# Expert layer, attention, expert layer on one core: the last combine split over VectorE, ScalarE and GpSimd

### What does this kernel compute?

```python
x = x + 0.5 * ffn(layernorm(x), ...)      # 8 experts, the best 2 of each token
x = x + attention(layernorm(x), ...)      # 16 heads of 8
x = x + 0.5 * ffn(layernorm(x), ...)
# ffn: sum over the token's 2 best experts of weight * ((silu(h @ Wg) * (h @ Wi)) @ Wo)
```

### Which lines change?

VectorE keeps one operation per tile, the first row. ScalarE multiplies the second row by its weight in place in `y_all`. GpSimd waits for four tiles of both, adds the four scaled second rows to `x_sb` in one operation of 128 x 512, and raises `combined` once per group.

```diff
@@ sync_program
             for i in range(4):
-                sp.wait_ge(q.combined, 4 * i + 4)
+                sp.wait_ge(q.combined, i + 1)
                 sp.dma_start(out.rearrange("(n p) d -> p n d", p=P)[:, 4 * i:4 * i + 4, :],
                              x_sb[:, 4 * i:4 * i + 4, :]).then_inc(stored_out, 16)
@@ gpsimd_program
+            q = ffn[1]
+            for i in range(GROUPS):
+                pool.wait_ge(q.half, 4 * i + 4)
+                pool.wait_ge(scaled, 4 * i + 4)
+                pool.tensor_tensor(out=x_sb[:, 4 * i:4 * i + 4, :], in0=x_sb[:, 4 * i:4 * i + 4, :],
+                                   in1=y_all[:, 4 * i:4 * i + 4, 1, :], op=ALU.add).then_inc(q.combined, 1)
@@ scalar_program
+            q = ffn[1]
+            for n in range(TILES):
+                act.wait_ge(q.gathered[n // 4], 32)
+                act.activation(y_all[:, n, 1, :], y_all[:, n, 1, :], ACT.Copy, scale=wts[:, n, 1:2]).then_inc(scaled, 1)
@@ vector_program
             q = ffn[1]
             for n in range(TILES):
-                for k in range(2):
-                    combine(dve, 1, n, 2, n // 4, k)
+                dve.wait_ge(q.gathered[n // 4], 32)
+                dve.scalar_tensor_tensor(out=x_sb[:, n, :], in0=y_all[:, n, 0, :], scalar=wts[:, n, 0:1], in1=x_sb[:, n, :],
+                                         op0=ALU.mult, op1=ALU.add).then_inc(q.half, 1)
```

More of the change, by code:

```diff
@@ L251, in macaron_kernel @@
             "a_vals", "a_vh", "a_vl", "a_op", "a_oB", "a_oA", "a_x"))
-        stored_out = sem("stored_out")
+        stored_out, scaled = sem("stored_out"), sem("scaled")
         a_pool_step, a_ob, a_bn, a_rec = map(sem, ("a_pool_step", "a_ob", "a_bn", "a_rec"))
@@ L814, in combine @@
             w = wts[:, ds(n, 1), :].rearrange("p a k -> p (a k)")
-            y = yg[:, r, k, :] if f == 0 else y_all[:, ds(n, 1), k, :].rearrange("p a d -> p (a d)")
+            y = yg[:, r, k, :]
             dve.scalar_tensor_tensor(out=xt, in0=y, scalar=w[:, k:k + 1], in1=xt, op0=ALU.mult, op1=ALU.add)\
```

### What did one profiled run look like?

How to read it: one execution, slowest core, us unless ns; L and a number is a source line. 1 busy time by engine, 2 the same in 40 slices (tenths; PEclk the granted TensorE clock), 3 DMA queues, 4 the chain that set the end, 5 groups by cost and what they waited for, 6 DMA issues and landing times.

```text
span 614.0 us, 11513 instructions
## 1 busy us (share of the span) xinstructions
PE 509.7 (83%) x3374; PEld 349.7 (57%) x3374; DVE 390.9 (64%) x852; ACT 318.4 (52%) x612; POOL 254.0 (41%) x410
## 2 busy tenths in 40 slices
PE   6139999999249999999999999998732799999960
PEld 6128888888224544454444554442332688888850
DVE  4845555555148888888888888882138555555536
ACT  3734333333111578888888888789640333333310
POOL 6884666675411112222222222111420566666730
PEclk9999999999655699999999999999955799999995
DMA  7781111111153334444544444411120111111116
GB/s 239 227 229 32 48 48 47 46 48 40 38 108 82 84 90 114 107 120 115 126 116 117 109 108 99 104 39 28 48 56 18 30 49 48 48 46 48 48 50 180
DMA packets 107953, 51.86 MB, mean 84 GB/s; under 512 B 73088, under 2 KB 94976, under 8 KB 107904
## 3 DMA queue, kind: packets, MB, share of 16 engines
q1 hardware_dynamic: 101856, 40.48, 25.9%
q0 software_dynamic: 4992, 10.23, 5.3%
q10 hardware_dynamic: 1056, 0.52, 0.3%
HBM read 30.76 MB, written 20.45 MB: 83 GB/s over the span
## 4 chain that ended last, share of the span: by engine, by line
PE 66%; DVE 13%; issue 6%; DMA 5%; POOL 5%; ACT 4%; SPq 1%; DVEq 0%; POOLq 0%; ACTq 0%
PE MISC L1136 11%; PE S L1156 11%; PE PVB L1184 9%; DVE mx L990 6%; PE ST L1127 6%; PE ST L1169 5%; PE S L1119 3%; PE ST L1121 3%; PE ST L1119 3%; PE S L1121 3%; PE S L1120 3%; PE ST L1120 3%; POOL w_exp L491 2%; ACT xn_v L642 2%; PE PVB L1114 2%
## 5 line engine op out<-in xcount | busy, mean ns | idle before, releaser
L990 DVE TENSOR_REDUCE mx<-S 128x1 f32<-128x512 f32 x256 | 171.0, 684 | 33.8 <-PE S L1156 32.1
L690 ACT ACTIVATE big<-ST 128x1024 f32<-128x1024 f32 x128 | 130.4, 1022 | 25.8 <-PE ST L1169 24.3
L1156 PE MATMUL S<-stack,qz 128*128 128x512 f32 x256 | 123.4, 489 | 7.7 <-DVE mx L990 3.0
L521 POOL DMA_INDIRECT y_tok<-big,idx x78 | 76.7, 983 | 63.0 <-ACT big L671 63.0
L1156 PEld LDWEIGHTS S<-stack,qz 128*128 128x128 f32 x256 | 51.9, 204 | 77.9 <-DVE mx L990 47.5
L929 DVE TENSOR_TENSOR big<-ST,big 128x512 f32<-128x512 f32 x78 | 53.9, 692 | 65.3 <-PE ST L1121 59.2
L515 POOL DMA_INDIRECT big<-x_tok,idx x78 | 76.0, 974 | 42.0 <-issue 23.2
L1136 PE MATMUL MISC<-w_exp,turned 128*128 x624 | 82.8, 276 | 1.4 <-ACT big L671 1.1
L1169 PE MATMUL ST<-stack,kz 128*128 128x512 f32 x256 | 82.4, 404 | 0.6 <-ACT big L690 0.2
L671 ACT ACTIVATE big<-MISC 128x128 f32<-128x128 f32 x78 | 21.7, 278 | 111.2 <-PE MISC L1136 111.2
L1136 PEld LDWEIGHTS MISC<-w_exp,turned 128*128 128x128 f32 x624 | 75.8, 192 | 2.2 <-issue 2.2
(11 more groups left out here) (158 smaller groups left out, 727.4 us busy)
## 6 DMA issues: line engine op xcount, KB each, us to landing
stack<-qk_hop SPq DMA_DIRECT2D x16, 512.0 KB, 4.1
qk_hop<-qk_hl SPq DMA_DIRECT2D x96, 64.0 KB, 2.0
big<-in_w_gate_up SPq DMA_DIRECT2D x8, 512.0 KB, 6.6
att_hop<-o_sb SPq DMA_DIRECT2D x16, 256.0 KB, 4.3
qz<-qk_hop SPq DMA_DIRECT2D x64, 48.0 KB
x_tok<-xn_v SPq DMA_DIRECT2D x8, 256.0 KB, 2.3
w_exp<-in_w_down SPq DMA_DIRECT2D x8, 256.0 KB, 5.9
yg<-y_tok SPq DMA_DIRECT2D x16, 128.0 KB, 2.2
```

The costliest lines, as they stand in the source:

```text
L521: pool.indirect_dma_start(y_tok, bass.IndirectOffsetOnAxis(ap=idx[:, j, 1:2], axis=0), y_out[:, j % 2, :], None).then_inc(q.stored[j % 2], 16)
L690: act.activation(prob[:, cp, b, :, :].rearrange("p c s -> p (c s)"), ST[k % 2][:, :], ACT.Exp, scale=HD ** -0.5).then_inc(a_exp, 1)
L990: dve.tensor_reduce(mx[:, c % 2, u:u + 1], SB[u % 2][:, :], X, ALU.max).then_inc(a_max, 1)
L1156: pe.matmul(SB[u % 2][:, :], qz[:, b, P * ch:P * (ch + 1)], k_st(r), start=True, stop=True).then_inc(a_s, 1)
```

### How fast was the old version?

| | |
|---|---|
| time, median of 3 runs | 615.82 us |
| profiled execution: its time, its span | 615.72 us, 614.0 us |
| VectorE busy, whole span | 390.9 us |
| ScalarE busy, whole span | 318.4 us |
| GpSimd busy, whole span | 254.0 us |
| last scatter issued | 593.93 us |
| first gather issued | 596.19 us |
| first combine | 599.88 us |

### Faster or slower?

Change in run time: +0.51%.

| | before | changed |
|---|---|---|
| time, median of 6 runs | 616.01 us | 619.87 us (618.54 to 620.49) |
| ratio to before | | 1.0051 (1.0037 to 1.0064), about +3.1 us |
| profiled execution: time, span | 615.72, 614.0 us | 620.13, 618.4 us |
| last scatter issued | 593.93 us | 595.77 us |
| last scatter issued to the end of the last add | 17.3 us | 15.85 us |

The last scatter of the profiled execution came 1.84 us later than before, ahead of anything that the change touches; the last two lines of the table are free of that. From the scatter on, the adds ended 1.5 us earlier, and the span ended 2.6 us later.

The account below looks back on a forecast made before the run. The prediction took VectorE's last 24 adds, not the gathers, as the bound: they would end at about 609.6 instead of 611.27, 1.7 us earlier, with the 2.7 us store tail unchanged, giving 614.2 us, range 612.9 to 615.9.

Parts of the forecast that it names:

- The store tail stays: End of the kernel: the last store still leaves 2.7 us of the span behind the last add, as before.
- The adds end 1.7 us earlier: Final adds: GpSimd's last add ends at about 609.6, which is 1.7 us before VectorE's 611.27 in the kernel before.
- the sum: Final adds: from 603.38 ScalarE needs about 4.8 us for three groups, to 608.2; GpSimd's last add ends at about 609.6.
- The gathers do not bound the adds: End of the kernel: the DMA's first long stretch is over between 605.5 and 606.5, so the last groups lie ready.
- ScalarE needs 1.6 us for four tiles and is the slower of the two: Final groups: ScalarE's scaling, about 1.6 us per four tiles, against VectorE's remaining adds of 1.3 us per group of four.
- GpSimd's add takes 1.27 us: Final groups: a GpSimd add of 512 elements, estimated between 0.46 us for 128 and 2.35 us for 1024.
- GpSimd and VectorE could hinder each other: Final adds, in SBUF: GpSimd's add doubles to 2.54 us, adds end at 612.3, time about 616.9 us; slower had chance 0.10.

### Why was the prediction wrong?

The main cause is GpSimd's closing drain, the instruction with which GpSimd ends its program. The last add on GpSimd makes it the last engine to reach the end of its program, and there it spends a further 6.5 us behind the end of the add; in the last 4 us of them no data moves. SyncE has the last store landed at about 613.9 in the profiled execution, and then waits 4.2 us for GpSimd, where it waited 0.2 us before. The prediction (614.2 us, range 612.9 to 615.9, against 619.87 measured) failed in its sentence "The store tail stays": it took the last store for the only thing behind the last add. Its term of 2.7 us from the end of the last add to the end of the span measured 6.8 us (611.62 to 618.4). In the trace of before the drain was already there, 7.7 us long and hidden from 593.7 to 601.4, so it could have been read and priced. An engine whose last instruction lay 19 us before the end was taken to be free of cost.

The step is isolated. A mere wait of GpSimd for the last combine, added to the kernel before, took it from 617.17 us, its median in those runs, to 621.65 us (0.66% by the ratio, about 4.1 us); with a tiny memset behind the wait it took 620.45 us. With the same split of the work but the wide adds on VectorE, so that GpSimd ends at the scatters again, the kernel took 613.97 us, 0.50% less than before (0.31 to 0.69%).

Point by point:

- *The adds end 1.7 us earlier.* This was right in size, and partly by luck. From the last scatter's issue to the last add's end took 15.85 us, where it took 17.3 before, 1.5 us less. But ScalarE was done 13.4 us after the last scatter, where the sum has 14.3, and the last add then waited 1.2 us more, for VectorE; the two errors nearly cancel. SyncE was through with its stores 1.5 us earlier (18.2 us after the last scatter, 19.7 before). Against the 4.0 us by which SyncE's last wait grew, this leaves a loss of about 2.5 us; the profiled spans give 2.6 us behind the last scatter. The ratio says about 3.1 us, with an interval of 2.3 to 3.9.
- *The gathers do not bound the adds.* This was only half right: once the adds are faster, they catch up with the gathers. ScalarE had to wait for each group, the last time 0.21 us, until 12.1 us after the last scatter. The DMA view of before also has three bursts behind its first long stretch where the prediction counts two; all three are stores, so nothing hangs on it.
- *ScalarE needs 1.6 us for four tiles and is the slower of the two.* Its new operation, which has no bias, took 1.28 us for four. That is still more than VectorE's 1.14 us where nothing hindered VectorE; in the last two groups VectorE needed 3.89 us for eight and ended later.
- *GpSimd's add takes 1.27 us.* It took 1.25 to 1.31 us.
- *GpSimd and VectorE could hinder each other.* The prediction had this as its way to a slower kernel and let GpSimd double. What happens is that VectorE stands still: one of its operations, which starts at 608.40 under GpSimd's add of 608.29 to 609.60, takes 1.35 us in place of 0.35, and one at 606.38, under the add before it, takes 1.04 us. With GpSimd's adds cut to one column, which leaves most of the second rows out of the result, no operation of VectorE took over 0.352 us and the last add started 1.1 us sooner after ScalarE's last group had begun. The hindrance and 1.07 us of the last add were gone, and the time was 617.80 us, level with before. So contention adds about 1.1 us to the loss, against the 4.0 us by which SyncE's last wait grew.
- *A later tail.* The last scatter came 1.84 us later in the changed kernel's profiled execution. The kernel before with only the wait behind its last combine showed 1.72 us of the same; the cause of this spread was not pursued. It isn't needed for the result: from the last scatter to the end of the span, the profiled executions differ from that of before by +3.3 us with the tiny memset, +3.7 us with the wait alone, -3.1 us with the wide adds on VectorE and +0.6 us with the adds of one column, where the ratios of their times give +3.3, +4.1, -3.1 and +0.3 us.

### What carries over to other kernels?

When work is moved to an engine that had finished early, look at what that engine still does at the end of its program, and add that behind the moved work: here 6.5 us of GpSimd's drain, five times the length of the add. In a kernel like this one, give GpSimd work that ends at least that long before the last store lands, and let another engine do what comes last, as VectorE did here. And where a wait at the end of the program names an engine that was long done, list every engine's closing instructions with their times.

### What did the runs show of the hardware?

GpSimd's drain at the end of the program costs nearly the same in all six traces: some 6.5 us from the end of its last instruction (an indirect DMA, an add of 128 x 512 or of 128 x 1, a memset), and 6.52 us behind a wait alone. SyncE's takes 7 ns in all of them, and TensorE's 0.79 us. What GpSimd does in that time no trace shows.

VectorE's operations on two SBUF inputs stood still under GpSimd's adds. In the timeline of VectorE in the changed kernel, the two that started under an add, of 606.02 to 607.28 and of 608.29 to 609.60, are

```profile
606.38 1.04 DVE L814 SCALAR_TENSOR_TENSOR x_sb<-big,wts,x_sb 128x128 f32<-128x128 f32 x1 [0.65 <-DMA big<-y_tok]
...
608.40 1.35 DVE L814 SCALAR_TENSOR_TENSOR x_sb<-big,wts,x_sb 128x128 f32<-128x128 f32 x1
```

The second ended at 609.75, 0.15 us after GpSimd's add, and had begun 0.11 us after it; the first ended 0.14 us after its add. An operation that was under way when the second add began, from 608.14 on, kept its 0.34 us. The Trainium skill, SBUF — State Buffer, in its section SBUF: two separate sides, says that an operation of VectorE with two SBUF inputs and a GpSimd operation that reads SBUF exclude each other, and that whichever starts first holds the shared ports for its whole length. By that rule, the trace agrees: 1.35 us for an operation of 0.35 us.
